# Reordering five queues and moving one operation to VectorE in a linear-attention and FP4 feed-forward kernel

## Chip, cores and metric

The kernel runs on one core of a Trainium2 chip. The metric is device time in microseconds (us), the median of several executions; lower is better.

## The reference

The input `x` has 32 x 256 rows of 128 numbers, 8192 rows in all. For each row on its own:

```
q, k, v = (x @ Wq), (x @ Wk), (x @ Wv)        # each 64 heads x 64
q = relu(q) * 64**-0.5;  k = relu(k)
kv  = sum over heads of outer(k, v)            # 64 x 64, of this row alone
out = (q @ kv) / (q @ sum_heads(k) + 1e-6)     # 64 x 64, flattened to 4096
x1  = layernorm(x + out @ Wo + bo)
# feed-forward, inputs and weights rounded to blocks of 16 in an FP4 grid
h   = silu(fp4(x1) @ fp4(w_gate).T) * (fp4(x1) @ fp4(w_up).T)     # 352 wide
y   = layernorm(x1 + fp4(h) @ fp4(w_down).T)
```

As the kernel has it, `out` is built from all pairs of heads of one row (the heads take the part of a sequence), after dividing by the norm, and each product is made of three bf16 matmuls (high x high, high x low, low x high), so every operand is split into a high part and a rest.

## The kernel before, in words

The 8192 rows are 64 tiles of 128. One iteration `n` works on five tiles at once, each at another stage. The names in the code: `t.front` (tile n: projections of v, k and q), `t.attend` (tile n-1: the per-row attention product), `t.mid` (tile n-2: the product with Wo), `t.back` (tile n-3: first layer norm, FP4 of x1, gate and up, FP4 of h), `t.end` (tile n-4: down product, second layer norm, store). There are 68 iterations. `front` is live in the first 64, `end` in the last 64.

Nothing is scheduled at run time. Each engine has an `iteration` function that lists its operations in order, and all waits are semaphores in that queue, so an operation that waits holds up all behind it on its engine:

- TensorE (PE): v0 to v3, transpose of the next x, k0 to k2, `h_transpose`, k3, `down`, q0, `out_group` 0, `k_sum`, out 1, `xq_transpose`, `gate_up`, q1, out 2 and 3, q2, out 4 and 5, two parts of Wo, q3, out 6, Wo, out 7, Wo. A projection chunk is 24 matmuls, an out group 24 shorter ones. Chunks and groups take turns in three PSUM slots, and each waits until the last user of its slot was read.
- ScalarE (ACT) takes high parts out of PSUM or SBUF (`v_hi`, `q_hi`, `o_hi`), copies q into the block diagonal buffer `q_bd` (`q_stay`, three copies), and copies transposed results (`hq_copy` takes what `h_transpose` made, and `down` waits for it).
- VectorE (DVE) computes the rests of v (`v_lo`), sums k over heads (`k_add` 1 to 3, then `k_fold` 0 to 2, each halving `k_acc`; TensorE's `k_sum` waits for the last), scales q by the k sums (`q_scale`), divides the out groups (`norm_o`, `recip`, `scale_o`), and does most of the layer norms and FP4 rounding.
- GpSimd (POOL) computes the rests of q and o (`q_lo`, `o_lo`), the reciprocal roots (`rstd_1`, `rstd_2`), one more copy into `q_bd` (`q_stay`), and the scaling back of the FP4 blocks (`x_back`, `h_back`).
- The queue of SyncE (SP) issues DMAs: half swaps of v, o and q between partition halves, loads and stores.

`scale_o(g)` waits for `o_lo(g - 2)` (two buffers `o32`), `x_one` on VectorE waits for `rstd_1` on GpSimd, and `v_lo(3)` stands behind `x_one`. Ahead of the tiles the weights are loaded and split: ScalarE writes the high part (`weight_hi`), VectorE the rest (`weight_lo`), and GpSimd makes the rest of Wo in one instruction (line 1054), which waits for the first tile's `k_fold` before it starts.

Of the kernel before, what the change touches and what calls it, by code (L numbers as in the profile page):

```python
# [28 lines left out]
ALU = mybir.AluOpType  # L29
# [3 lines left out]
P = 128  # L33
DIM = 128
# [3 lines left out]
T = 128  # L38
# [81 lines left out]
def attention_ffn(nc, x, wq, wk, wv, wo, bo, w_gate, w_up, w_down, out):  # L120
# [5 lines left out]
    with ctx:  # L126
# [28 lines left out]
        warm = sb("warm", [P, 1])  # L155
        consts = sb("consts", [P, 6])
        r1, x1, xm, xq = (sb(v, [T, DIM]) for v in ("r1", "x1", "xm", "xq"))
# [8 lines left out]
        mv1, mv2 = sb("mv1", [T, 2]), sb("mv2", [T, 2])  # L166
        small = sb("small", [T, 6])
        ve1, rs1, ve2, rs2, nm, nb = (small[:, i:i + 1] for i in range(6))

# [6 lines left out]
        def slot_cols(u):  # L176
# [45 lines left out]
        (s_hmax, s_hsc, s_hrs, s_hn, s_hm, s_hk, s_ht, s_hs, s_hq, s_hps, s_hqT, s_dn, s_x1b, s_r2, s_st2, s_agg2,  # L222
         s_ve2, s_rs2, s_nm, s_nb, s_yo, s_store) = (sem(f"s_{v}") for v in (
             "hmax hsc hrs hn hm hk ht hs hq hps hqT dn x1b r2 st2 agg2 ve2 rs2 nm nb yo store").split())

# [33 lines left out]
        def _(sp):  # L259
# [34 lines left out]
            def iteration(t):  # L294
                if t.attend:
                    sp.wait_ge(s_qlo, (t.n * NC))
                    q_move(1, 0)
                    q_move(1, 1)
                if t.mid:
                    groups, om = ((t.m + 1) * NG), [(t.m * 48 + 16 * i) for i in range(3)]  # L300
                    sp.wait_ge(s_ohi, groups)
                    sp.wait_ge(s_olo, groups)
                    move(o4[t.par], osw, s_oswap, om[0], 0)
                if t.front:
                    vm, chunks = [(t.n * 48 + 16 * i) for i in range(3)], ((t.n + 1) * NC)
                    sp.wait_ge(s_vhi, chunks)
                    sp.wait_ge(s_read["v"], chunks)
                    move(v4[t.par], vsw, s_vswap, vm[0], 0)
                if t.mid:
                    move(o4[t.par], osw, s_oswap, om[1], 1)  # L310
                if t.front:
                    move(v4[t.par], vsw, s_vswap, vm[1], 1)
                if t.mid:
                    move(o4[t.par], osw, s_oswap, om[2], 2)
                if t.live(-2):
                    sp.wait_ge(s_xps, t.n + 2)
                    sp.dma_start(x_in[:, :], x_t[bass.ts(t.n + 2, T), :]).then_inc(s_x, 16)
                if t.mid:
                    if t.back:
                        sp.wait_ge(s_r1, t.b + 1)  # L320
                    sp.dma_start(x_res[:, :], x_t[bass.ts(t.m, T), :]).then_inc(s_xres, 16)
                if t.front:
                    move(v4[t.par], vsw, s_vswap, vm[2], 2)
                if t.end:
                    sp.wait_ge(s_yo, t.e + 1)
                    sp.dma_start(out_t[bass.ts(t.e, T), :], y_out[:, :]).then_inc(s_store, 16)
                if t.front:
                    if t.attend:
                        sp.wait_ge(s_done["out"], ((t.o + 1) * NG))
                    else:  # L330
                        sp.wait_ge(s_clear, 2)
                    sp.wait_ge(s_qhi, ((t.n + 1) * NC))
                    q_move(0, 0)
                    q_move(0, 1)
# [169 lines left out]
        def _(act):  # L504
# [5 lines left out]
            def weight_hi(k):  # L510
# [8 lines left out]
            nc.scalar.copy(w_gu[:, :].rearrange("p (g n) -> p g n", g=2),  # L519
                           ps[:, GU_BANK:GU_BANK + 2, 0:FFN]).then_inc(s_ffnw, 1)  # L520
            def weight_o_hi():
                act.wait_ge(s_wload["o"], 32)
                nc.scalar.copy(w_o[:, 0, :], stage["o"]).then_inc(s_whi["o"], 1)
# [88 lines left out]

            def y(t):
                if t.end:
                    act.wait_ge(s_store, 16 * (t.e + 1))
                    act.wait_ge(s_nb, t.e + 1)
                    nc.scalar.activation(y_out[:, :], r2[:, :], ACT.Identity, bias=nb[:, 0:1],
                                         scale=rs2[:, 0:1]).then_inc(s_yo, 1)

            def o_hi(t, g):  # L620
# [12 lines left out]
            def iteration(t):  # L633
                v_hi(t, 0)
                v_hi(t, 1)
                v_hi(t, 2)
                if t.is_(0):
                    weight_hi("q")
                v_hi(t, 3)
                x_hi(t)  # L640
                k_first(t)
                if t.is_(0):
                    weight_o_hi()
                q_stay(t, 1, 0)
                q_stay(t, 0, 1)
                hq_copy(t)
                q_stay(t, 0, 0)
                k_sums(t)
                if t.is_(1):
                    down_weights()  # L650
                x1_keep(t)
                xq_copy(t)
                q_hi(t, 0)
                sigmoid(t)
                o_hi(t, 0)
                o_hi(t, 1)
                y(t)
                q_hi(t, 1)
                o_hi(t, 2)
                o_hi(t, 3)  # L660
                q_hi(t, 2)
                o_hi(t, 4)
                h_step(t)
                o_hi(t, 5)
                q_hi(t, 3)
                o_hi(t, 6)
                o_hi(t, 7)
# [11 lines left out]
        def _(dve):  # L679
# [3 lines left out]
            nc.vector.memset(consts[:, 4:5], 1.0)  # L683
            nc.vector.memset(consts[:, 5:6], -1.0)
            nc.vector.memset(consts[:, 1:2], EPS_LN).then_inc(s_consts, 1)
# [30 lines left out]

            def weight_lo(k):
                dve.wait_ge(s_whi[k], 1)
# [7 lines left out]
                last.then_inc(s_wlo[k], 1)  # L726

            weight_lo("v")
            weight_lo("k")

# [174 lines left out]
            def mean_2(t):  # L905
                if t.end:
                    nc.vector.bn_aggr(mv2[:, :], st2[:, :]).then_inc(s_agg2, 1)

            def gate_sig(t):
                if t.back:  # L910
                    dve.wait_ge(s_sig, t.b + 1)
                    nc.vector.tensor_tensor(sig[:, :], TB0[:, 0:FFN], sig[:, :], ALU.mult).then_inc(s_gs, 1)
# [44 lines left out]
            def iteration(t):  # L957
                residual_1(t)
                stats_1(t)
                before_mean_1(t)  # L960
                mean_1(t)
                v_lo(t, 0)
                v_lo(t, 1)
                v_lo(t, 2)
                if t.is_(0):
                    weight_lo("q")
                x_one(t)
# [12 lines left out]
                x_step(t)  # L980
                k_fold(t, 1)
                x_round(t)
                k_fold(t, 2)
                norm_o(t, 0)
                x_grid(t)
                recip(t, 0, 1)
                stats_2(t)
# [23 lines left out]
                h_top(t)  # L1011
                scale_o(t, 4)
                scale_o(t, 5)
                q_scale(t, 3)
# [14 lines left out]
        def _(pool):  # L1029
# [21 lines left out]
            nc.gpsimd.memset(vst[1][:, 1, :, :, HALF:VS], 0.0).then_inc(s_clear, 1)  # L1051
            pool.wait_ge(s_tree, 3)
            pool.wait_ge(s_whi["o"], 1)
# [34 lines left out]
            def rstd_2(t):  # L1088
                if t.end:
                    rstd(t.e, s_agg2, mv2, ve2, rs2, s_ve2, s_rs2)  # L1090
                    nc.gpsimd.tensor_tensor(nm[:, :], mv2[:, 0:1], consts[:, 5:6], ALU.mult).then_inc(s_nm, 1)
                    pool.wait_ge(s_rs2, t.e + 1)
                    pool.wait_ge(s_nm, t.e + 1)
                    nc.gpsimd.tensor_tensor(nb[:, :], nm[:, :], rs2[:, :], ALU.mult).then_inc(s_nb, 1)

            def q_stay(t):
# [6 lines left out]
                pool.wait_ge(s_qlo, t.n * NC)  # L1103
                if t.mid:
                    pool.wait_ge(s_olo, t.o * NG)
                if t.back:
                    pool.wait_ge(s_x1, t.b + 1)
                if t.end:
                    pool.wait_ge(s_hq, t.e + 1)
                held = qnat[64:128, 1, 1].rearrange("p k e s -> p k (e s)")  # L1110
# [16 lines left out]
            def h_back(t):  # L1127
                if t.end:
                    pool.wait_ge(s_hs, t.e + 1)
                    nc.gpsimd.tensor_tensor(blocks(h[:, :]), blocks(h[:, :]), per_block(hsc[:, 0, :], h[:, :]),  # L1130
                                            ALU.mult).then_inc(s_hq, 1)

            def iteration(t):
                rstd_1(t)
                h_back(t)
                q_stay(t)
# [7 lines left out]
                o_lo(t, 3)  # L1144
                x_bias(t)
                q_lo(t, 2)
                o_lo(t, 4)
                o_lo(t, 5)
                q_lo(t, 3)
                o_lo(t, 6)  # L1150
                o_lo(t, 7)

# [25 lines left out]
```

## Time and profile before

| | us |
|---|---|
| median of 3 runs | 2274.82 (2273.57 to 2275.15) |
| the profiled execution, its own time | 2273.57 |
| its span | 2271.8 |
| PE busy | 2051.0 (90%) |
| DVE busy | 1826.3 (80%) |
| POOL busy | 1692.1 (74%) |
| ACT busy | 1514.7 (67%) |

The span is what the hardware profiler saw of the program, 1.8 us less than the time of the same execution. Busy shares are means over the whole span; a timeline row has its start, its duration, engine and line, what it wrote and read, how many instructions are merged in it, and, in brackets, the idle time of the engine ahead of it with what ended that. A matmul's duration includes its way through the array; the next one starts some 0.03 to 0.06 us after it.

### The profile page before, as it was taken

How to read it: one execution, taken by the hardware profiler on the slowest of the kernel's cores; microseconds unless marked ns; L12 is line 12 of the kernel's file. 1: busy time of each engine (PE TensorE's matmuls, PEld its weight loads, DVE VectorE, ACT ScalarE, POOL GpSimd, SP SyncE). 2: the span in 40 equal slices, each digit the busy share in tenths (PEclk: the TensorE clock that was granted, in tenths of full speed). 3: DMA queues.
4: the chain of work that ended last, by engine and by line, in shares of the span. 5: the costliest groups of instructions: out<-in, count | busy, mean ns of one | idle time of the engine just before them, and what ended most of it. 6: DMA issues, size and time to landing. Idle time of an engine off the chain costs nothing.

```text
span 2271.8 us, 88368 instructions
## 1 busy us (share of the span) xinstructions
PE 2051.0 (90%) x37963; PEld 1961.6 (86%) x37963; DVE 1826.3 (80%) x3870; ACT 1514.7 (67%) x2698; POOL 1692.1 (74%) x2192
## 2 busy tenths in 40 slices
PE   4799999999999999999999999999999999999975
PEld 4788998898898898898898899898899899889874
DVE  6778888888888888888888888888888888888874
ACT  4566667766766766766776776776766676666661
POOL 4577787787787787787787778778778778778772
PEclk8999999999999999999999999999999999999996
DMA  6466656656756666756756765765765665665661
GB/s 194 99 132 148 140 128 143 144 130 138 150 126 135 149 132 132 158 126 132 158 126 133 152 131 129 155 134 126 152 136 126 149 140 127 145 145 126 140 130 33
DMA packets 523213, 308.29 MB, mean 136 GB/s; under 512 B 275590, under 2 KB 497734, under 8 KB 522310
## 3 DMA queue, kind: packets, MB, share of 16 engines
q1 hardware_dynamic: 522822, 302.65, 61.8%
q8 instruction: 298, 4.88, 0.9%
q14 instruction: 93, 0.76, 0.1%
HBM read 17.38 MB, written 4.19 MB: 9 GB/s over the span
## 4 chain that ended last, share of the span: by engine, by line
PE 55%; POOL 18%; issue 10%; ACT 9%; DVE 6%; DMA 1%; DVEq 0%; POOLq 0%; ACTq 0%; SPq 0%
PE ps L408 15%; PE ps L361 12%; PE ps L363 12%; PE ps L362 12%; POOL o_st L1074 8%; POOL q_nat L1064 7%; ACT q_bd L564 6%; PE ps L434 3%; DVE o L804 2%; ACT hqT L571 2%; DVE q L780 2%; POOL small L1082 2%; PE ps L445 1%; ACT ks L577 1%; POOL small L1080 1%
## 5 line engine op out<-in xcount | busy, mean ns | idle before, releaser
L1074 POOL TENSOR_TENSOR o_st<-o,o_st 128x256 bf16<-128x256 f32 x1024 | 660.8, 682 | 4.6 <-ACT o_st L630 4.6
L1064 POOL TENSOR_TENSOR q_nat<-q,q_nat 128x512 bf16<-128x512 f32 x512 | 591.1, 1179 | 32.3 <-ACT q_nat L597 32.3
L630 ACT CAST o_st<-o 128x256 bf16<-128x256 f32 x1024 | 358.4, 404 | 312.4 <-DVE o L804 308.8
L361 PE MATMUL ps<-v_st,q_bd 128*128 128x66 bf16 x4096 | 455.6, 198 | 52.2 <-DVE o L804 47.3
L361 PEld LDWEIGHTS ps<-v_st,q_bd 128*128 128x128 bf16 x4096 | 419.1, 114 | 71.2 <-DVE o L804 65.6
L804 DVE TENSOR_TENSOR o<-ps,rec 128x512 f32<-128x512 f32 x512 | 345.5, 685 | 140.3 <-POOL o_st L1074 134.6
L362 PE MATMUL ps<-v_st,q_bd 128*128 128x66 bf16 x4096 | 453.3, 197 | 0.0
L363 PE MATMUL ps<-v_st,q_bd 128*128 128x66 bf16 x4096 | 451.9, 196 | 0.0
L362 PEld LDWEIGHTS ps<-v_st,q_bd 128*128 128x128 bf16 x4096 | 417.0, 116 | 0.2 <-issue 0.2
L363 PEld LDWEIGHTS ps<-v_st,q_bd 128*128 128x128 bf16 x4096 | 416.3, 115 | 0.0
L597 ACT CAST q_nat<-q 128x512 bf16<-128x512 f32 x512 | 292.1, 617 | 146.2 <-DVE q L780 146.2
L408 PE MATMUL ps<-w_o,o_st 128*128 128x128 bf16 x6144 | 376.7, 220 | 3.4 <-DMA o_st<-swap 3.4
L763 DVE TENSOR_TENSOR v_st<-ps,v_st 128x1024 bf16<-128x1024 f32 x256 | 312.7, 1223 | 78.1 <-ACT v_st L540 64.1
L361 PE MATMUL ps<-xT,w_q 128*128 128x128 bf16 x2048 | 359.0, 220 | 8.2 <-DVE q L780 8.0
L564 ACT COPY q_bd<-q_nat 64x2048 bf16<-64x2048 bf16 x192 | 363.5, 1893 | 3.9 <-POOL q_nat L1064 0.8
L361 PE MATMUL ps<-xT,w_v 128*128 128x128 bf16 x2048 | 351.0, 220 | 12.5 <-DVE v_st L763 6.6
L363 PE MATMUL ps<-xT,w_q 128*128 128x128 bf16 x2048 | 358.8, 220 | 0.0
L362 PE MATMUL ps<-xT,w_q 128*128 128x128 bf16 x2048 | 358.7, 220 | 0.0
L408 PEld LDWEIGHTS ps<-w_o,o_st 128*128 128x128 bf16 x6144 | 352.2, 114 | 4.4 <-DMA o_st<-swap 4.4
L361 PE MATMUL ps<-xT,w_k 128*128 128x128 bf16 x2048 | 351.5, 220 | 0.3 <-DVE v_st L763 0.3
L362 PE MATMUL ps<-xT,w_k 128*128 128x128 bf16 x2048 | 351.4, 220 | 0.0
L363 PE MATMUL ps<-xT,w_k 128*128 128x128 bf16 x2048 | 351.3, 220 | 0.0
(128 smaller groups left out, 5307.7 us busy)
## 6 DMA issues: line engine op xcount, KB each, us to landing
q_bd<-q_nat SPq DMA_DIRECT2D x256, 256.0 KB, 3.9
swap<-v_st SPq DMA_DIRECT2D x64, 576.0 KB, 5.2
v_st<-v_st SPq DMA_DIRECT2D x64, 576.0 KB, 5.5
v_st<-swap SPq DMA_DIRECT2D x64, 576.0 KB, 5.3
swap<-o_st SPq DMA_DIRECT2D x64, 512.0 KB, 4.9
o_st<-o_st SPq DMA_DIRECT2D x64, 512.0 KB, 6.8
o_st<-swap SPq DMA_DIRECT2D x64, 512.0 KB, 5.5
x_in<-in_L_attn_x SPq DMA_DIRECT2D x64, 64.0 KB, 5.3
```

The costliest lines, as they stand in the source:

```text
L361: nc.tensor.matmul(dst, lhs(0), rhs(0), start=True, stop=False)
L362: nc.tensor.matmul(dst, lhs(0), rhs(1), start=False, stop=False)
L363: return nc.tensor.matmul(dst, lhs(1), rhs(0), start=False, stop=True)
L408: last = nc.tensor.matmul(Y, omat[t.par][:, lo, j // EB, :, j % EB], womat[:, lw, j, :], start=(j == 0 and k == 0), stop=(j == HALF - 1 an ...
L434: last = nc.tensor.matmul(DN, hqT[0:kn, c, :], w_dn[0:kn, c, :], start=(c == 0), stop=(c == len(DOWN) - 1))
L564: nc.scalar.copy(qbd[rows, l, :, a, e:e + HALF, :].rearrange("p k e s -> p k (e s)"), qnat[rows, l, a].rearrange("p k e s -> p k (e s)")). ...
L597: last = nc.scalar.copy(qnat[:, 0, a, :, c * EC:(c + 1) * EC, :], src[:, a])
L630: last = nc.scalar.copy(ost[1 - t.par][:, 0, :, a, g * G:(g + 1) * G, :], src[:, a])
L763: nc.vector.tensor_tensor(lo, slot_cols(("v", c)).rearrange("p e t -> p t e"), hi, ALU.subtract).then_inc(s_read["v"], 1)
L804: nc.vector.tensor_tensor(o32[:, g % OR, :].rearrange("p (s b e) -> p s b e", b=2, e=HALF), slot_cols(("out", g))[:, :, 0:PW].rearrange("p ...
L1064: last = nc.gpsimd.tensor_tensor(qnat[:, 1, a, :, e, :], src[:, a], qnat[:, 0, a, :, e, :], ALU.subtract)
L1074: last = nc.gpsimd.tensor_tensor(lo[:, :, a], src[:, a], hi[:, :, a], ALU.subtract)
```

## The change

Nothing is computed differently but the last step of the second layer norm, which is written `(r2 - mean) * rstd` on VectorE and no more `r2 * rstd + (-mean * rstd)` on ScalarE. The parts:

- **SP**: the first o swap is issued ahead of the two q moves, no longer behind them.
- **ACT**: `hq_copy` goes from third to second place among the three `q_stay` copies; `y` leaves; the high part of Wq is made ahead of the tiles.
- **DVE**: `v_lo(0)` goes ahead of `mean_1`; `norm_o(0)` goes ahead of `k_fold(2)` (and `x_round` behind it), `recip` ahead of `x_grid`; `y` is new, between `scale_o(4)` and `scale_o(5)`; the rest of Wq is made ahead of the tiles.
- **POOL**: the two small products `nm` and `nb` leave; `h_back` goes from behind the next iteration's `rstd_1` to between `o_lo(6)` and `o_lo(7)`; `q_lo(3)` goes behind `o_lo(7)`; `x_bias` goes behind `o_lo(5)`; `q_stay` waits for less; the rest of Wo no longer waits for the first tile's `k_fold`.

```diff
@@ SP
             def iteration(t):
-                if t.attend:
-                    sp.wait_ge(s_qlo, (t.n * NC))
-                    q_move(1, 0)
-                    q_move(1, 1)
                 if t.mid:
                     ...
                     move(o4[t.par], osw, s_oswap, om[0], 0)
+                if t.attend:
+                    sp.wait_ge(s_qlo, (t.n * NC))
+                    q_move(1, 0)
+                    q_move(1, 1)
@@ ACT
                            ps[:, GU_BANK:GU_BANK + 2, 0:FFN]).then_inc(s_ffnw, 1)
+            weight_hi("q")
-            def y(t):
-                if t.end:
-                    act.wait_ge(s_store, 16 * (t.e + 1))
-                    act.wait_ge(s_nb, t.e + 1)
-                    nc.scalar.activation(y_out[:, :], r2[:, :], ACT.Identity, bias=nb[:, 0:1],
-                                         scale=rs2[:, 0:1]).then_inc(s_yo, 1)
                 v_hi(t, 2)
-                if t.is_(0):
-                    weight_hi("q")
                 v_hi(t, 3)
                 ...
                 q_stay(t, 1, 0)
+                hq_copy(t)
                 q_stay(t, 0, 1)
-                hq_copy(t)
                 q_stay(t, 0, 0)
                 ...
                 o_hi(t, 1)
-                y(t)
                 q_hi(t, 1)
@@ DVE
-            def weight_lo(k):
+            for k in "vkq":
                 ...
+            def y(t):
+                if t.end:
+                    dve.wait_ge(s_rs2, t.e + 1)
+                    dve.wait_ge(s_store, 16 * (t.e + 1))
+                    nc.vector.scalar_tensor_tensor(out=y_out[:, :], in0=r2[:, :], scalar=mv2[:, 0:1],
+                                                   in1=rs2[:, 0:1].to_broadcast([T, DIM]), op0=ALU.subtract,
+                                                   op1=ALU.mult).then_inc(s_yo, 1)
                 before_mean_1(t)
+                v_lo(t, 0)
                 mean_1(t)
-                v_lo(t, 0)
                 v_lo(t, 1)
                 v_lo(t, 2)
-                if t.is_(0):
-                    weight_lo("q")
                 x_one(t)
                 ...
                 k_fold(t, 1)
+                norm_o(t, 0)
+                k_fold(t, 2)
                 x_round(t)
-                k_fold(t, 2)
-                norm_o(t, 0)
+                recip(t, 0, 1)
                 x_grid(t)
-                recip(t, 0, 1)
                 ...
                 scale_o(t, 4)
+                y(t)
                 scale_o(t, 5)
@@ POOL
-            pool.wait_ge(s_tree, 3)
             pool.wait_ge(s_whi["o"], 1)
             nc.gpsimd.tensor_tensor(w_o[:, 1, :], stage["o"], w_o[:, 0, :], ALU.subtract).then_inc(s_wlo["o"], 1)
                     rstd(t.e, s_agg2, mv2, ve2, rs2, s_ve2, s_rs2)
-                    nc.gpsimd.tensor_tensor(nm[:, :], mv2[:, 0:1], consts[:, 5:6], ALU.mult).then_inc(s_nm, 1)
-                    ...
-                    nc.gpsimd.tensor_tensor(nb[:, :], nm[:, :], rs2[:, :], ALU.mult).then_inc(s_nb, 1)
                 pool.wait_ge(s_qlo, t.n * NC)
-                if t.mid:
-                    pool.wait_ge(s_olo, t.o * NG)
                 if t.back:
+                    pool.wait_ge(s_rs1, t.b + 1)
                     pool.wait_ge(s_x1, t.b + 1)
-                if t.end:
-                    pool.wait_ge(s_hq, t.e + 1)
             def h_back(t):
-                if t.end:
-                    pool.wait_ge(s_hs, t.e + 1)
+                if t.back:
+                    pool.wait_ge(s_hs, t.b + 1)
             def iteration(t):
                 rstd_1(t)
-                h_back(t)
                 q_stay(t)
                 ...
                 o_lo(t, 3)
-                x_bias(t)
                 q_lo(t, 2)
                 o_lo(t, 4)
                 o_lo(t, 5)
-                q_lo(t, 3)
-                o_lo(t, 6)
-                o_lo(t, 7)
+                x_bias(t)
+                o_lo(t, 6)
+                h_back(t)
+                o_lo(t, 7)
+                q_lo(t, 3)
```

## Rows read from the trace of the kernel before

**Rows 1.** The page: busy us (share of the span) xinstructions of each engine

```profile
PE 2051.0 (90%) x37963; PEld 1961.6 (86%) x37963; DVE 1826.3 (80%) x3870; ACT 1514.7 (67%) x2698; POOL 1692.1 (74%) x2192
```

**Rows 2.** Who waited for whom: total us, times, longest us

```profile
PE ps L434 <- ACT hqT L571: 67.5, 64, 1.1
```

**Rows 3.** Timeline of ScalarE in steady state (line 577 twice gives the period)

```profile
1026.53 0.27 ACT L577 COPY ks<-ps 128x128 f32<-128x128 f32 x1 [1.72 <-PE ps L445]
...
1052.31 3.81 ACT L564 COPY q_bd<-q_nat 64x2048 bf16<-64x2048 bf16 x2
1056.14 0.59 ACT L571 COPY hqT<-ps 128x128 f32<-128x128 f32 x3
1056.76 1.90 ACT L564 COPY q_bd<-q_nat 64x2048 bf16<-64x2048 bf16 x1
1060.37 0.27 ACT L577 COPY ks<-ps 128x128 f32<-128x128 f32 x1 [1.72 <-PE ps L445]
...
1061.99 1.14 ACT L597 CAST q_nat<-q 128x512 bf16<-128x512 f32 x2 [0.41 <-DVE q L780]
```

**Rows 4.** Timeline of TensorE, same iteration

```profile
1053.87 0.50 PE L427 MATMUL ps<-ident,h 128*128 128x128 f32 x3
...
1058.90 0.19 PE L361 MATMUL ps<-v_st,q_bd 128*128 128x66 bf16 x1
...
1059.85 0.49 PE L445 MATMUL ps<-k_acc,both 128*128 128x128 f32 x2
...
1067.84 0.22 PE L361 MATMUL ps<-v_st,q_bd 128*128 128x66 bf16 x1 [0.42 <-DVE o L804]
```

**Rows 5.** Timeline of VectorE, same iteration

```profile
1050.78 0.34 DVE L843 SCALAR_TENSOR_TENSOR x<-r,mv,small 128x128 f32<-128x128 f32 x1
1051.04 1.22 DVE L763 TENSOR_TENSOR v_st<-ps,v_st 128x1024 bf16<-128x1024 f32 x1
...
1059.51 0.28 DVE L756 TENSOR_TENSOR k_acc<-k_acc 128x128 f32<-128x128 f32 x1
1059.89 0.17 DVE L788 TENSOR_SCALAR nrm<-ps 128x8 f32<-128x8 f32 x1
1059.97 0.28 DVE L889 TENSOR_TENSOR xq<-xq,xm 128x128 f32<-128x128 f32 x1
```

**Rows 6.** Timeline of GpSimd, same iteration

```profile
1049.42 0.55 POOL L1082 TENSOR_TENSOR small<-small,consts 128x1 f32<-128x1 f32 x1
1049.94 0.79 POOL L1130 TENSOR_TENSOR h<-h,hsc 128x352 f32<-128x352 f32 x1
...
1063.27 0.19 POOL L1094 TENSOR_TENSOR small<-small 128x1 f32<-128x1 f32 x1
1063.41 2.32 POOL L1064 TENSOR_TENSOR q_nat<-q,q_nat 128x512 bf16<-128x512 f32 x2
```

**Rows 7.** Timeline, VectorE and GpSimd around the quantising of w_down

```profile
62.39 3.70 POOL L1111 TENSOR_TENSOR q_bd<-q_nat,consts 64x2048 bf16<-64x2048 bf16 x1
...
62.66 3.81 DVE L708 TENSOR_TENSOR o_st<-o_st 128x352 f32<-128x352 f32 x1
```

**Rows 8.** Timeline of the start: ScalarE, GpSimd, VectorE

```profile
36.16 3.60 ACT L523 CAST w_o<-o_st 128x4096 bf16<-128x4096 f32 x1
...
42.74 7.96 POOL L1054 TENSOR_TENSOR w_o<-o_st,w_o 128x4096 bf16<-128x4096 f32 x1 [5.85 <-DVE k_acc L756]
...
43.53 1.23 DVE L780 SCALAR_TENSOR_TENSOR q<-ps,ks 128x1024 f32<-128x1024 f32 x1 [0.88 <-ACT ks L577]
...
57.08 1.23 DVE L780 SCALAR_TENSOR_TENSOR q<-ps,ks 128x1024 f32<-128x1024 f32 x1 [2.84 <-PE ps L363]
```

**Rows 9.** Timeline of the end: TensorE, VectorE, ScalarE

```profile
2205.62 0.22 PE L361 MATMUL ps<-v_st,q_bd 128*128 128x66 bf16 x1 [0.82 <-ACT q_bd L564]
...
2252.58 0.29 DVE L894 TENSOR_TENSOR r<-ps,x1b 128x128 f32<-128x128 f32 x1 [1.74 <-PE ps L434]
...
2269.31 0.49 ACT L617 ACTIVATE y_out<-r,small 128x128 f32<-128x128 f32 x1 [4.06 <-POOL small L1094]
```

More of the change, by code:

```diff
@@ L155, in attention_ffn @@
         warm = sb("warm", [P, 1])
-        consts = sb("consts", [P, 6])
+        consts = sb("consts", [P, 5])
         r1, x1, xm, xq = (sb(v, [T, DIM]) for v in ("r1", "x1", "xm", "xq"))
@@ L166, in attention_ffn @@
         mv1, mv2 = sb("mv1", [T, 2]), sb("mv2", [T, 2])
-        small = sb("small", [T, 6])
-        ve1, rs1, ve2, rs2, nm, nb = (small[:, i:i + 1] for i in range(6))
+        ve1, rs1, ve2, rs2 = (sb(v, [T, 1]) for v in ("ve1", "rs1", "ve2", "rs2"))
         ps = ctx.enter_context(nc.psum_tensor("ps", [P, 8, 512], F32))
@@ L222, in attention_ffn @@
         (s_hmax, s_hsc, s_hrs, s_hn, s_hm, s_hk, s_ht, s_hs, s_hq, s_hps, s_hqT, s_dn, s_x1b, s_r2, s_st2, s_agg2,
-         s_ve2, s_rs2, s_nm, s_nb, s_yo, s_store) = (sem(f"s_{v}") for v in (
-             "hmax hsc hrs hn hm hk ht hs hq hps hqT dn x1b r2 st2 agg2 ve2 rs2 nm nb yo store").split())
+         s_ve2, s_rs2, s_yo, s_store) = (sem(f"s_{v}") for v in (
+             "hmax hsc hrs hn hm hk ht hs hq hps hqT dn x1b r2 st2 agg2 ve2 rs2 yo store").split())
         PER = {"k": NC - 1, "v": NC, "q": NC, "out": NG}
@@ L683, in _ @@
             nc.vector.memset(consts[:, 4:5], 1.0)
-            nc.vector.memset(consts[:, 5:6], -1.0)
             nc.vector.memset(consts[:, 1:2], EPS_LN).then_inc(s_consts, 1)
@@ L726, in weight_lo @@
                 last.then_inc(s_wlo[k], 1)
-            weight_lo("v")
-            weight_lo("k")
             def down_quantise():
@@ L1090, in rstd_2 @@
                     rstd(t.e, s_agg2, mv2, ve2, rs2, s_ve2, s_rs2)
-                    nc.gpsimd.tensor_tensor(nm[:, :], mv2[:, 0:1], consts[:, 5:6], ALU.mult).then_inc(s_nm, 1)
-                    pool.wait_ge(s_rs2, t.e + 1)
-                    pool.wait_ge(s_nm, t.e + 1)
-                    nc.gpsimd.tensor_tensor(nb[:, :], nm[:, :], rs2[:, :], ALU.mult).then_inc(s_nb, 1)
             def q_stay(t):
```

## The prediction

> **What bounds the kernel now.** I read the page first: no engine is full, TensorE is at 90%, VectorE 80%, GpSimd 74% [rows 1]. That is no answer, so I read the timeline of each engine over one steady iteration. The period is the distance of two copies of the k sums: 1060.37 - 1026.53 = 33.84 us [rows 3]; times in the rows of steady state are all of this one iteration, and I write them as 58.90 for 1058.90. The reader is to look there for who holds whom, in order:
>
> - TensorE waits once an iteration for `hq_copy`: 67.5 us in 64 times, 1.05 us each [rows 2]. ScalarE is late with it since two `q_stay` copies (3.81 us) stand ahead; `h_transpose` was over at 53.87 + 0.50 = 54.37, the copy starts at 56.14 [rows 3, 4].
> - `out_group(0)` starts at 58.90, and the last `q_stay` ends at 56.76 + 1.90 = 58.66: only 0.24 us earlier [rows 3, 4].
> - `k_sum` starts at 59.85, as the last matmul of that group leaves; `k_fold(2)` was done at 59.51 + 0.28 = 59.79 [rows 4, 5].
> - From there: k sums on ScalarE 60.37, then VectorE's `q_scale(0)`, then `q_hi(0)` 61.99 to 63.13 [rows 3], and GpSimd's `q_lo(0)` at 63.41 [rows 6]. The small product `nb` ends at 63.27 + 0.19 = 63.46, so `q_lo(0)` comes at once behind it, some 0.2 us after `q_hi(0)` would have let it go.
> - From `q_lo(0)` on GpSimd runs without a gap to its `rstd_1`, and `out_group(4)` waits 0.42 us for a `scale_o` that waits for `o_lo(0)` [rows 4]. This stretch passes its start time on to TensorE, and TensorE on to the next iteration.
>
> So the cycle is: k0 to k2, `h_transpose`, ScalarE's copies, out 0, `k_sum`, `q_scale(0)`, `q_hi(0)`, `q_lo(0)`, `o_lo`, out 5, rest of TensorE's list.
>
> **The change part by part, in one steady iteration.**
>
> `hq_copy` one place forward. It can start at 54.42, takes 0.62 us to the next copy (56.14 to 56.76), and two `q_stay` follow (3.81): 54.42 + 0.62 + 3.81 = 58.85, and with 0.06 us for the semaphore `out_group(0)` starts at 58.91. It started at 58.90. The 1.05 us wait at `down` vanishes and comes back whole ahead of `out_group(0)`, since the same four copies are ahead of that group as before: 0.0 us.
>
> `norm_o(0)` ahead of `k_fold(2)`. This is the costly edit. `norm_o(0)` waits for the end of `out_group(0)`, and behind it in VectorE's queue now stands the fold that TensorE's next instruction waits for. Out 0 takes 0.95 us (58.90 to 59.85); `norm_o(0)` starts 0.04 us later (59.89), the next operation 0.08 us after that (59.97) [rows 5], the fold takes 0.28 and the semaphore 0.06 us: 58.91 + 0.95 + 0.04 + 0.08 + 0.28 + 0.06 = 60.32 for `k_sum`, 0.47 us later than 59.85. K sums, `q_scale(0)`, `xq_transpose` and `q_hi(0)` go with it; the last then ends at 63.60. The VectorE work in front (residual, folds 0 and 1) is no cover, it is done before out 0.
>
> `nm` and `nb` removed. `q_lo(0)` now waits for `q_hi(0)` alone and starts at 63.60 + 0.07 = 63.67 to 63.69, against 63.41: of 0.47 us lost, 0.2 is got back, 0.27 us stays. The scale_o behind it and out 5 move by as much: +0.27.
>
> `h_back` inside GpSimd's stretch, `q_lo(3)` last, `x_bias` later. GpSimd's `rstd_1` ended at 49.42 + 0.55 = 49.97, 0.8 us before `x_one` at 50.78 [rows 5, 6]. Now `h_back` (0.76 us to the next) stands ahead of it, and the stretch starts 0.27 later: `x_one` can go at about 51.05; the new `y` (below) and a short wait of `o_lo(6)` for ScalarE add 0.1 to 0.25. Say 51.25. `v_lo(3)` begins 0.26 behind it and takes 1.22: 52.73 plus 0.06. TensorE's k2, which needs that PSUM slot, starts one chunk (24 matmuls, 1.34 us) before 53.87, at 52.53, and with the +0.27 at 52.80. So all slack is used up; the two loops close at the same period, and where two equal loops meet each small delay counts: I add 0.04. The q moves leave when `q_lo(3)` ends, some 0.8 us before `x_one`, so at about 50.4 and 8.5 us ahead of out 0; queue SP holds them now behind the o swap, whose data GpSimd finishes first, and what follows them there, the v swap, waits for `v_lo(3)` in any case. The waits dropped or added in `q_stay` are on things done earlier. `h_transpose` never waits in steady state, before or after.
>
> `y` on VectorE. 0.34 us by its twin `x_one` [rows 5], in a place where VectorE waited for `o_lo(3)` anyway; `scale_o(5)` then comes 0.1 to 0.3 us later, and out 7 that waits for it has over 1 us. ScalarE gets 0.5 us free where it waits anyway. `v_lo(0)` ahead of `mean_1`, and the new places of `recip` and `x_round`, are 0 to 0.1 us, taken up by VectorE's waits for TensorE's chunks. Cost 0, bar the 0.04 above.
>
> Sum: +0.31 us for each of the 60 full iterations, 18.6 us. The three before them have no `rstd_2`, and so get nothing back: 3 x 0.47 = 1.4 us.
>
> **Start.** GpSimd's rest of Wo (7.96 us) waited for the folds and ran 42.74 to 50.70; the high part is there at 36.16 + 3.60 = 39.76 [rows 8]. It now starts at 39.8 and ends at 47.8. That looks like 2.9 us won. But the folds of the first tile begin at about 40.6, and VectorE can stand still under a long GpSimd instruction: a VectorE addition of 352 columns with both inputs in SBUF took 3.81 us, where one of 128 takes 0.28 [rows 5], and ended 0.38 us after GpSimd's instruction of 62.39 to 66.09 [rows 7]. `k_fold` is of that kind. Then the folds run 47.8 to 49.3, and `q_scale(0)` moves from 43.53 to 50.0. The later q chunks share one PSUM slot, three chunks and three `q_scale` in turn, each 2 us for the half clocked chunk and 1.2 to 1.3 for the scale: 50.0 + 3 x 3.4 = 60.2 for `q_scale(3)`, or 60.6 with the 2.8 us that the last chunk took; it was at 57.08. +3.5 us.
>
> The Trainium skill (SBUF — State Buffer, "Who interferes with whom") says that a VectorE instruction with two SBUF inputs contends with a GpSimd instruction that reads SBUF, and that whoever is second fully blocks. By it the start is +3.5 us, without it -2.9; the row of 3.81 us agrees with it.
>
> Splitting Wq ahead of the tiles (3.6 us ScalarE, 4.5 us VectorE) delays `v_lo(0)` by 4.5 us, but VectorE and TensorE both stood still there before, as the split came in the middle of the v chunks and the second x tile comes late. 0, or 1 us either way.
>
> **End.** In iteration 64 no projections hide anything. `q_lo(3)`, now the last of GpSimd's stretch, comes 3.3 us later (two `o_lo` of 1.3 and `h_back`), and ScalarE's copies wait for it; about half of that was idle time ahead of out 0 (2205.62 [rows 9]): +1.6, between 0 and 3.3. `h_back` ahead of `o_lo(7)` adds 0.8 to the last o swaps. Against it: the last `down` but one no longer waits for `h_back`, which frees 1.74 us of VectorE's wait, and the last `y` comes without two small products and ScalarE's 0.49 us, -0.65 [rows 9]. Net 0.
>
> Sum: 18.6 + 1.4 + 3.5 + 0 = +23.5 us on the profiled execution's own 2273.57 (span 2271.8 and 1.8 around it) gives 2297.1; that execution is 1.25 us under the median of 2274.82, so I say 2297.5.
>
> **Rivals.** A measurement of this kernel tells from no change what is over 0.2% (4.5 us).
>
> - *The hq wait is really won* (faster). If out 0 did not hang on ScalarE's last copy, TensorE would keep 1.05 us an iteration: less 0.27, 0.8 x 60 = -47 us, about 2230. For it: the largest wait of TensorE in the table goes [rows 2]. Against: the copies end 0.24 us before out 0 already [rows 3, 4]. It decides if the copies end more than 0.3 us earlier than I work out. Chance 6%.
> - *Slack takes the fold* (same). If `k_sum` came only some 0.2 us late, what `nb` gives back would cover it, and only start and end stay: 2272 to 2279. Against: 0.47 us is made of four row distances, two of which (0.95, 0.28) can't shrink. Chance 9%.
> - *GpSimd's loop is the longer* (slower still). If `y`, which reads two SBUF operands, and `h_back` push `x_one` by 0.2 us more than I take, k2 waits, and with it everything to out 0: +0.5 to +0.7 us an iteration, 2309 to 2320. Chance 18%.
> - *Forecast*, 67%: 2283 to 2308, the low end with the start at -2.9 and +0.15 an iteration.
>
> Range over these: 2278 to 2315. Faster 0.07, same 0.09, slower 0.84.
>
> **What would show it.** Right: no wait at `down`, a new one of about 1.0 us ahead of out 0 with ScalarE's `q_stay` named; a wait of 0.4 to 0.5 us at `k_sum` for `k_fold`; period 34.1 to 34.2; `q_lo(0)` released by ScalarE; first `k_fold` 7 us long. Wrong: a period under 34.0, waits at k2 for `v_lo(3)` of more than 0.1 us, or `out_group(0)` waiting for a DMA.

## The result: 4.2% slower, and the profile after

The changed kernel takes 2373.8 us (median of 4 runs, 2352.8 to 2376.55) against 2274.84 us: ratio 1.0419, interval 1.0367 to 1.047. I had said 2297.5 us and at most 2315. The direction was right; 99 us were lost instead of 23. The profiled execution took 2365.52 us, with a span of 2363.7 us. Ratios and intervals count fast runs only, medians count all: the one run counted slow (2400.39 us, experiment 4) is in its median and not in its ratio.

Who waited, after (total us, times, longest):

```profile
PE ps L360 <- ACT q_bd L564: 73.4, 64, 2.2
PE ps L360 <- DVE o L790: 66.9, 117, 2.6
PE ps L444 <- DVE k_acc L742: 37.4, 64, 8.6
...
PE ps L433 <- ACT hqT L571: 7.4, 4, 5.4
```

TensorE's 67.5 us wait for `hqT` [rows 2] is down to 7.4 us in 4 times, and 73.4 us for the `q_bd` copies ahead of out 0 stand in its place. `k_sum` now waits 37.4 us for the fold, 8.6 of them in the first tile. That is as forecast.
```profile
1039.64 0.69 DVE L790 TENSOR_TENSOR o<-ps,rec 128x512 f32<-128x512 f32 x1 [0.27 <-POOL o_st L1066]
1040.25 0.71 DVE L899 SCALAR_TENSOR_TENSOR y_out<-r,mv,rs 128x128 f32<-128x128 f32 x1
1040.91 0.69 DVE L790 TENSOR_TENSOR o<-ps,rec 128x512 f32<-128x512 f32 x1
...
1073.79 0.69 DVE L790 TENSOR_TENSOR o<-ps,rec 128x512 f32<-128x512 f32 x1 [0.28 <-POOL o_st L1066]
1074.40 4.22 DVE L899 SCALAR_TENSOR_TENSOR y_out<-r,mv,rs 128x128 f32<-128x128 f32 x1
1078.54 0.68 DVE L790 TENSOR_TENSOR o<-ps,rec 128x512 f32<-128x512 f32 x1
```

and GpSimd's timeline beside the second:

```profile
1072.37 2.58 POOL L1066 TENSOR_TENSOR o_st<-o,o_st 128x256 bf16<-128x256 f32 x4
1074.91 2.31 POOL L1056 TENSOR_TENSOR q_nat<-q,q_nat 128x512 bf16<-128x512 f32 x2
1077.16 1.31 POOL L1066 TENSOR_TENSOR o_st<-o,o_st 128x256 bf16<-128x256 f32 x2
1080.04 1.31 POOL L1066 TENSOR_TENSOR o_st<-o,o_st 128x256 bf16<-128x256 f32 x2 [1.57 <-ACT o_st L623]
```

`y` starts 0.6 us after `scale_o(4)` both times. The first gets in where GpSimd goes over from `o_lo(3)` to `q_lo(2)`, and takes 0.71 us. The second misses that place, waits through `q_lo(2)` and `o_lo(4)`, and ends at 1078.62, 0.15 us after GpSimd's last instruction at 1078.47, when GpSimd has nothing left to do: `o_lo(5)` waits for `o_hi(5)`, that for `scale_o(5)`, and that stands behind `y`. `x_one` of the same form, done while GpSimd is idle, takes 0.34 us [rows 5].

What a long `y` does to TensorE, in the same iteration:

```profile
1079.27 0.22 PE L360 MATMUL ps<-v_st,q_bd 128*128 128x66 bf16 x1 [1.82 <-DVE o L790]
...
1090.72 0.23 PE L360 MATMUL ps<-xT,w_k 128*128 128x128 bf16 x1 [0.26 <-DVE v_st L749]
```

Out 7 waits 1.82 us for `scale_o(5)`, which stood behind `y`, and k2 waits 0.26 us for `v_lo(3)`. Both waits are there behind each of the 20 long `y` (1.4 to 1.8 and 0.25 to 0.38 us).

Of the 64 `y` in the trace, 20 take 4.2 us. The distances of the k sums' copies on ScalarE from the fifth on give the whole account, against 33.84 us before. They fall into three kinds only when TensorE's granted clock is read beside them:

| after, 59 periods | number | mean us |
|---|---|---|
| no long `y`, full clock (1.00, 2.4 GHz) throughout | 22 | 34.16 |
| with a long `y` | 20 | 36.59 |
| no long `y`, but some 3 us at the half clock (0.50, 1.2 GHz) | 17 | 35.05 |

16 of the 17 stand right behind a period with a long `y`. The one behind the `y` shown (period, then the stretch of it; us, busy us of the engines, PEclk, DMA share, GB/s), and what it does to the first matmuls of `gate_up`, which take 0.83 us in the iteration before:

```profile
1060.50:1097.10 36.60, 32.01 (x593) 30.39 (x594) 31.85 (x62) 22.96 (x41) 25.88 (x32) 1.00 0.61 131
1099.16:1102.57 3.41, 2.96 (x25) 2.18 (x22) 2.76 (x7) 1.76 (x6) 1.82 (x4) 0.50 0.82 176
```

```profile
1063.83 0.83 PE L459 MATMUL ps<-w_gu,xqT 128*128 128x352 f32 x2 [0.45 <-ACT xqT L587]
...
1100.90 1.51 PE L459 MATMUL ps<-w_gu,xqT 128*128 128x352 f32 x2 [0.45 <-ACT xqT L587]
```

In the kernel before the granted clock is 1.00 from 180 to 2177 us.

59 periods together are 82.3 us longer than before; up to the fifth k sums it is 10.2 us (190.60 against 180.38), behind the last one -0.6. Sum 91.9, the difference of the spans. So the undisturbed period is the one forecast (34.15), and the rest comes with `y`: 20 x 2.43 = 49 us from the waits, and 17 x 0.89 = 15 us from the half clock that followed 16 times. In the case shown TensorE stood still for 1.82, 0.26, 1.12 and 0.46 us between the long `y` and the fall of the clock; without a long `y` only the last two are there, and of the 20 periods that neither have one nor follow one a single one shows the half clock. Why four of the 20 were not followed by a fall is not shown.

TensorE after, same stretch as [rows 4], shows the two steps that made the 34.16:

```profile
1060.50 0.22 PE L360 MATMUL ps<-v_st,q_bd 128*128 128x66 bf16 x1 [1.12 <-ACT q_bd L564]
...
1061.96 0.49 PE L444 MATMUL ps<-k_acc,both 128*128 128x128 f32 x2 [0.46 <-DVE k_acc L742]
```

### The profile page after: what moved, and what is told of

Its sections match the earlier page's. It is cut to its first block, busy times and chain, and to the rows that moved or that the text cites. A ratio compares the mean times of both kernels' runs of the same rounds, so it can differ in the third digit from the quotient of the medians.

```text
span 2363.7 us, 88235 instructions
## 1 busy us (share of the span) xinstructions
PE 2079.3 (88%) x37963; PEld 1977.0 (84%) x37963; DVE 1937.1 (82%) x3933; ACT 1489.2 (63%) x2634; POOL 1676.8 (71%) x2064
## 4 chain that ended last, share of the span: by engine, by line
PE 46%; POOL 18%; ACT 16%; DVE 13%; issue 6%; DMA 1%; DVEq 0%; ACTq 0%; SPq 0%; POOLq 0%
PE ps L360 11%; ACT q_bd L564 11%; PE ps L362 10%; PE ps L361 10%; PE ps L407 10%; POOL o_st L1066 8%; POOL q_nat L1056 8%; DVE q L766 4%; DVE o L790 3%; ACT q_nat L597 2%; PE ps L444 1%; PE ps L459 1%; ACT hqT L571 1%; DVE v_st L749 1%; PE ps L426 1%
## 5 line engine op out<-in xcount | busy, mean ns | idle before, releaser
L360 PE MATMUL ps<-v_st,q_bd 128*128 128x66 bf16 x4096 | 462.9, 200 | 139.5 <-ACT q_bd L564 73.4
L361 PE MATMUL ps<-v_st,q_bd 128*128 128x66 bf16 x4096 | 459.4, 199 | 0.0
L362 PE MATMUL ps<-v_st,q_bd 128*128 128x66 bf16 x4096 | 458.3, 198 | 0.0
L360 PE MATMUL ps<-xT,w_v 128*128 128x128 bf16 x2048 | 352.1, 221 | 20.6 <-DVE v_st L749 14.6
L360 PE MATMUL ps<-xT,w_k 128*128 128x128 bf16 x2048 | 352.0, 220 | 5.3 <-DVE v_st L749 5.3
L361 PE MATMUL ps<-xT,w_v 128*128 128x128 bf16 x2048 | 352.2, 221 | 0.0
L362 PE MATMUL ps<-xT,w_v 128*128 128x128 bf16 x2048 | 352.2, 221 | 0.0
```

What stands on the lines that cost most here:

```text
L360: nc.tensor.matmul(dst, lhs(0), rhs(0), start=True, stop=False)
L361: nc.tensor.matmul(dst, lhs(0), rhs(1), start=False, stop=False)
L362: return nc.tensor.matmul(dst, lhs(1), rhs(0), start=False, stop=True)
```

## The experiments

Two theories of the surplus of some 60 to 70 us: **port**, `y` waits for GpSimd and sometimes misses its place; **orders**, the new places of `h_back`, `q_lo(3)` and the fold make the uneven periods, and `y` only shows them. The first four tell them apart.

**1. y back on ScalarE, all else changed.**

```diff
 # from the changed kernel
-                y(t)                      # VectorE, between scale_o(4) and scale_o(5)
+                y(t)                      # ScalarE, behind o_hi(1); nm and nb on GpSimd again
```

> The changed kernel with y back on ScalarE and nm, nb back on GpSimd, all other edits kept. Port theory (y has two SBUF inputs, waits for GpSimd, and when it misses one gap it waits for several GpSimd instructions): no long y, even periods of about 34.3 us (0.47 us over 33.84, as nb gives nothing back), with 10 us more at the start: 2305 to 2318 us. Rival (the new orders of h_back, q_lo(3) and the fold make the uneven periods, and y only shows them): periods still reach 36 us, time over 2340 us.

2316.16 us, ratio 1.0182 (1.0167 to 1.0197). Median period 34.35, the largest 35.25; the five over 35 are those with a stretch at the half clock. Port theory.

**2. y on VectorE, where GpSimd is idle.**

```diff
 # from the changed kernel, VectorE (the store on SP follows)
                 x_recip(t)
+                if t.end and t.e:
+                    y(t.e - 1)
                 x_norm(t)
                 residual_2(t)
...
                 scale_o(t, 4)
-                y(t)
+                if t.end and t.e == NT - 1:    # the last tile's y stays where it was
+                    y(t.e)
                 scale_o(t, 5)
```

> The changed kernel with y still on VectorE in the same form, but done one iteration later, ahead of x_norm, where GpSimd stands idle; the store follows it. Port theory: every y takes 0.34 us, all periods 34.1 to 34.2 us, 2298 to 2310 us. Rival (orders): uneven periods stay, over 2340 us.

2302.78 us, ratio 1.0123 (1.0108 to 1.0138); every period past the start 34.1 to 34.5 and at full clock, and the `y` instruction in the trace (duration ns, min/median/max):

```profile
L901 DVE SCALAR_TENSOR_TENSOR y_out<-r,mv,rs x64: 298/301/350, 223.4 to 2300.4; 128x128 f32<-128x128 f32 x64
```

The same instruction on the same engine, half an iteration later: 71 us are gone.

**3. GpSimd gives way.**

```diff
 # from the changed kernel, GpSimd
+                if t.end:
+                    pool.wait_ge(s_yo, t.e + 1)
                 q_lo(t, 2)
```

> The changed kernel with one wait more: GpSimd waits for y ahead of q_lo(2), so that it leaves a gap there. Port theory: y takes 0.5 to 0.75 us each time and never 4.2 us; GpSimd loses 0.2 to 0.3 us an iteration; 2302 to 2320 us. Rival (orders): no change, about 2370 us.

2306.49 us, ratio 1.0142 (1.0125 to 1.0159). The place of `y` is unchanged and so are all orders; GpSimd only waits, 0.23 us each time (the instruction's durations in ns, and below them who waited for it, total us and times):

```profile
L899 DVE SCALAR_TENSOR_TENSOR y_out<-r,mv,rs x64: 341/700/711, 202.2 to 2301.7; 128x128 f32<-128x128 f32 x64
...
  POOL q_nat L1056: 13.7, 60
```

An added wait makes the kernel 67 us faster. It is the strictest of the tests, since nothing moved. The half clock is left in one period of 59.

**4. The kernel before with y alone on VectorE.**

```diff
 # from the kernel before
-                y(t)                      # ScalarE
+                y(t)                      # VectorE, between scale_o(4) and scale_o(5); nm, nb gone
```

> The kernel before with y alone moved to VectorE between scale_o(4) and scale_o(5), nm and nb gone. Port theory: long y of 4.2 us appear here too in some iterations, each costing 2.5 to 3.5 us; over 2285 us. Rival (y only suffers in the new order): y at most 0.7 us, and with nb gone 0.2 us less an iteration, 2260 to 2272 us.

2367.65 us, ratio 1.0381 (1.0322 to 1.044). This part alone loses nearly as much as the whole change. 26 of 64 `y` are long, and longer than in the changed kernel, 4.63 us, since `x_bias` is one more GpSimd instruction in the row (VectorE, then GpSimd):

```profile
1152.93 4.63 DVE L905 SCALAR_TENSOR_TENSOR y_out<-r,mv,small 128x128 f32<-128x128 f32 x1
```

```profile
1151.55 1.95 POOL L1075 TENSOR_TENSOR o_st<-o,o_st 128x256 bf16<-128x256 f32 x3
1153.45 0.45 POOL L1116 TENSOR_TENSOR x_res<-x_res,bo_b 128x128 f32<-128x128 f32 x1
1153.87 2.30 POOL L1065 TENSOR_TENSOR q_nat<-q,q_nat 128x512 bf16<-128x512 f32 x2
1156.12 1.29 POOL L1075 TENSOR_TENSOR o_st<-o,o_st 128x256 bf16<-128x256 f32 x2
1158.99 1.31 POOL L1075 TENSOR_TENSOR o_st<-o,o_st 128x256 bf16<-128x256 f32 x2 [1.57 <-ACT o_st L623]
```

Its undisturbed periods are 33.63 us: the 0.2 us of `nb`, as worked out. Those with a long `y` are 36.06 us at full clock (6) and 37.62 with a stretch at the half clock (19), so the same wait of 2.43 us is in both kernels, and the half clock costs more here.

**5. Is it the second SBUF input?** `y` as an instruction that reads one SBUF tensor.

```diff
 # from the changed kernel, VectorE
-                    nc.vector.scalar_tensor_tensor(out=y_out[:, :], in0=r2[:, :], scalar=mv2[:, 0:1],
-                                                   in1=rs2[:, 0:1].to_broadcast([T, DIM]), op0=ALU.subtract,
-                                                   op1=ALU.mult).then_inc(s_yo, 1)
+                    nc.vector.tensor_scalar(y_out[:, :], r2[:, :], mv2[:, 0:1], rs2[:, 0:1], ALU.subtract,
+                                            ALU.mult).then_inc(s_yo, 1)
```

> The changed kernel with y as a tensor_scalar (mean and rstd as two scalars per partition, one SBUF tensor read instead of two), in the same place. If it is the second SBUF input that makes y wait for GpSimd, y takes 0.2 to 0.35 us, periods 34.1 us, about 2302 us. If any VectorE form that takes the shared path waits (as h_scale, a tensor_scalar, took 0.57 us instead of 0.17), long y stay: 2340 us or more.

2374.14 us, ratio 1.0421 (1.0406 to 1.0437): no help, 25 long `y`.

```profile
L899 DVE TENSOR_SCALAR y_out<-r,mv,rs x64: 336/637/4168, 201.5 to 2367.8; 128x128 f32<-128x128 f32 x64
```

So a second full tensor from SBUF is not the condition; an f32 tensor_scalar from SBUF to SBUF, with mean and rstd as scalars per partition, waits in the same way. The Trainium skill (SBUF — State Buffer, "Who interferes with whom") has both: two SBUF inputs contend with a GpSimd instruction that reads SBUF, and `tensor_scalar` can enter a 2-port mode that contends too. Both runs agree with that, as far as it says who waits for whom. The runs show that `y` waits for GpSimd's instructions; that what they share is a port is the account of the Trainium skill (same section), and no run here isolates it.

**6. The fold alone.**

```diff
 # from the kernel before, VectorE
                 k_fold(t, 1)
+                norm_o(t, 0)
+                k_fold(t, 2)
                 x_round(t)
-                k_fold(t, 2)
-                norm_o(t, 0)
+                recip(t, 0, 1)
                 x_grid(t)
-                recip(t, 0, 1)
```

> The kernel before with only norm_o(0) ahead of k_fold(2), and x_round and recip as in the change. My working: k_sum 0.47 us later and nothing to give it back, period 34.31 us, 60 x 0.47 + 1.4 = 29.6 us: 2300 to 2308 us, with a wait of 0.45 us at k_sum. Rival (TensorE's later waits take it up): within 5 us of before.

2304.37 us, ratio 1.0121 (1.0105 to 1.0136), period 34.30 (forecast 34.31). The wait stands where the working put it, and is as large:

```profile
1041.67 0.49 PE L445 MATMUL ps<-k_acc,both 128*128 128x128 f32 x2 [0.46 <-DVE k_acc L756]
```

**7. The start, both edits, and the one of Wo alone.**

```diff
 # from the kernel before: both runs
-            pool.wait_ge(s_tree, 3)
 # and in the first also
+            weight_hi("q")                # ScalarE, ahead of the tiles
-                if t.is_(0):
-                    weight_hi("q")
+            weight_lo("q")                # VectorE, ahead of the tiles
-                if t.is_(0):
-                    weight_lo("q")
```

> The kernel before with only the two edits of the start: Wq split ahead of the tiles, and the rest of Wo without the wait for k_fold. Theory from the changed kernel's trace: 9 to 10 us more at the first k sums, one fold of 7 us, 2282 to 2286 us. Rival (that delay came from other edits, or is caught up): under 2279 us.

> The kernel before with only the rest of Wo no longer waiting for the first tile's k_fold. My working: the first folds wait for a GpSimd instruction of 8 us, first k sums 6.5 us later, 3.5 us left at the end: 2276 to 2281 us. Rival (the rest of Wo is simply earlier): 2.9 us less, 2270 to 2273 us.

2280.73 us for both (ratio 1.0018, 1.0009 to 1.0028; 10 runs) and 2280.95 us for Wo alone (1.0016, 1.0007 to 1.0026; 10 runs), against 2276.6 us beside them. Wo alone, VectorE and GpSimd:

```profile
40.54 7.04 DVE L756 TENSOR_TENSOR k_acc<-k_acc 128x512 f32<-128x512 f32 x3
...
48.77 1.23 DVE L780 SCALAR_TENSOR_TENSOR q<-ps,ks 128x1024 f32<-128x1024 f32 x1 [1.18 <-ACT ks L577]
```

```profile
38.31 7.95 POOL L1053 TENSOR_TENSOR w_o<-o_st,w_o 128x4096 bf16<-128x4096 f32 x1 [2.06 <-ACT w_o L523]
```

The three folds, 1.48 us of work in the kernel before, take 7.04 and end at 47.58, 1.3 us behind the end of GpSimd's instruction at 46.26. `q_scale(0)` is 5.2 us later than in [rows 8], and of that some 4 us last to the end (I had 6.5 and 3.5; GpSimd's instruction starts at 38.31 here and not at 39.8, as ScalarE's high part of Wo was ready earlier). In the profiled run of both edits the first k sums come at 53.0, 4.6 us later still, but the medians do not tell the two kernels apart: the Wq edit costs the end nothing that these runs can show, though the profiled span is 2.8 us longer.

**8. GpSimd's new order alone**, with SP's and the changed waits of `q_stay`.

```diff
 # from the kernel before, GpSimd
-                h_back(t)                 # behind rstd_1, of tile n-4
...
-                x_bias(t)                 # behind o_lo(3)
...
-                q_lo(t, 3)                # ahead of o_lo(6)
+                x_bias(t)                 # behind o_lo(5)
                 o_lo(t, 6)
+                h_back(t)                 # of tile n-3
                 o_lo(t, 7)
+                q_lo(t, 3)
```

> The kernel before with only GpSimd's new order (h_back between o_lo(6) and o_lo(7), q_lo(3) last, x_bias later, the waits of q_stay) and the order of SP that goes with it. My working: x_one 0.5 us later, its slack 0.2 to 0.3 us short of that at v_lo(3) and k2, so 0 to 0.2 us an iteration: 2272 to 2288 us. Rival (q_move or out 0 now waits for the late q_lo(3)): a DMA or q_bd wait at out 0 and over 2290 us.

2274.96 us, ratio 0.9993 (0.9983 to 1.0002), median period 33.83 (33.71 to 34.15): it costs nothing where no other edit delays GpSimd's row.

**9. A version that beats both.** From experiment 2: `y` on VectorE in GpSimd's idle window, on the kernel before, and then with `hq_copy` in second place too.

```diff
 # from the kernel before: nm, nb and ScalarE's y gone, VectorE:
                 x_recip(t)
+                if t.end and t.e:
+                    y(t.e - 1)           # the last tile's y behind scale_o(4)
                 x_norm(t)
 # the second run also, ScalarE:
                 q_stay(t, 1, 0)
+                hq_copy(t)
                 q_stay(t, 0, 1)
-                hq_copy(t)
```

> The kernel before with nm and nb gone and y on VectorE, one iteration later ahead of x_norm, where GpSimd is idle and VectorE waited 0.35 us for down. Port theory with my working of nb: no long y, period 33.6 us, 60 x 0.2 = 12 us less: 2258 to 2266 us, faster than both. Rival (y in front of the folds delays k_sum as norm_o did): period 33.9 us or more, 2275 to 2285 us.

> The fastest kernel so far (y on VectorE in the idle window, nm and nb gone, all else as before) with hq_copy in second place as in the change. My working: the wait at down goes and comes back ahead of out 0, no gain: within 3 us of it, 2260 to 2267 us. Rival (the hq wait is really won once nb is gone): 1 us an iteration, under 2215 us.

The first: 2263.7 us, ratio 0.9941 (0.9925 to 0.9956), period 33.63. The second: 2257.4 us, 0.9909 (0.9894 to 0.9924), period 33.48, the fastest kernel of the study. It is 6 us better than the first, where I expected nothing. TensorE and VectorE of the second:

```profile
1053.30 0.22 PE L362 MATMUL ps<-v_st,q_bd 128*128 128x66 bf16 x1 [1.12 <-ACT q_bd L565]
1054.13 0.47 PE L446 MATMUL ps<-k_acc,both 128*128 128x128 f32 x2
```

```profile
1051.82 0.29 DVE L889 TENSOR_TENSOR r<-ps,x1b 128x128 f32<-128x128 f32 x1
...
1053.57 0.29 DVE L749 TENSOR_TENSOR k_acc<-k_acc 128x128 f32<-128x128 f32 x1
```

The wait for `hqT` did turn into one of 1.12 us ahead of out 0, as worked out. But `residual_2` stands ahead of the folds on VectorE and no longer waits for `down`. The last fold is done at 1053.86, 0.27 us ahead of `k_sum`, which now starts 0.83 us after out 0 and not 0.95 [rows 4]. So in the kernel before `k_sum` was held by the fold (59.79 against 59.85) for about 0.12 us, which I had read as the length of out 0.

## Why the prediction was wrong, point by point

- **The failed step: "`y` on VectorE ... Cost 0, bar the 0.04 above".** It was costed by its twin `x_one`, 0.34 us, "in a place where VectorE waited for `o_lo(3)` anyway", with 0.1 to 0.3 us for `scale_o(5)` behind it and no term for a wait of `y` itself. In place it takes some 0.7 us in most iterations and 4.2 us in 20 of 64, and out 7, whose slack of over 1 us was to cover it, waits up to 1.82 us. It costs about 70 us: 2373.8 against 2302.78 with `y` in the idle window, and 2306.49 with GpSimd giving way. The twin ran while GpSimd was idle; that made it no twin. And the hole was there only because GpSimd was at work, on the `o_lo(3)` that VectorE waited for (its row in the kernel before is below). The evidence lay in the rows I used for the start: an addition held up for the whole of a GpSimd instruction [rows 7]. I applied it to `k_fold` and not to `y`, which I only named as a reader of two SBUF operands in a rival. The runs show that such a gap is not always got, and that a lost one can cost the whole row of instructions until GpSimd runs dry. The half clock behind the long waits, some 15 us of the 64, was in no term and no rival either.

```profile
1039.31 0.69 DVE L804 TENSOR_TENSOR o<-ps,rec 128x512 f32<-128x512 f32 x1 [0.57 <-POOL o_st L1074]
```

- **The third rival** (GpSimd's loop the longer) came nearest, as it named `y`'s operands, but its mechanism, k2 waiting 0.2 us more for `x_one`, was the small part: k2 waits 0.26 us behind a long `y` only, so the sign that I gave for being wrong did show, while out 7 waits 1.82. Its 2309 to 2320 us were too low by 50.
- **`norm_o(0)` ahead of `k_fold(2)`**: right. Forecast 0.47 us at `k_sum`, a wait of 0.46 in the changed kernel and alone; 28 us alone. Alone, `k_sum` starts 1.42 us behind out 0 against 0.95 before, which is the 0.47. But the 0.95 itself was set by the fold and was not the length of out 0, as experiment 9 shows; that did no harm here, as both sides of the difference had it.
- **`nm` and `nb`**: right, 0.2 us an iteration (33.63 in both runs without them, against 33.84).
- **`hq_copy`**: the wait moved as I said, 1.05 us at `down` to 1.12 us at out 0. Its worth was missed by 0.15 us an iteration; in the changed kernel that gain can't show, as `norm_o(0)` holds the last fold anyway.
- **`h_back`, `q_lo(3)`, `x_bias`, SP's order**: 0 alone, as against the 0.04 us an iteration that I added for equal loops; in the changed kernel they were not tested apart.
- **Sum of the steady state without `y`**: forecast 34.15, measured 34.16, and 34.13 with `y` in the idle window.
- **Start**: sign and mechanism right for Wo (7 us fold, +4 us instead of +3.5). In the changed kernel the first k sums came at 52.8, against 43.2, and 10.2 us of delay were left at the fifth tile, where the sum had 4.9 (3.5 and three steps of 0.47 of the fold order). So this term was too small by 5 us in the profiled run; the split of Wq, put at nothing, goes with 4.6 us at the first k sums (experiment 7), though the medians there show none of it at the end.
- **End**: forecast 0, measured -0.6 behind the last k sums.
- Whether a given `y` gets the place between `o_lo(3)` and `q_lo(2)` stays open: the two shown start alike to 0.01 us, 0.61 us behind `scale_o(4)`. What decides it was not tested.

## What to carry to other kernels

The forms of VectorE instruction measured here, `tensor_tensor` and `scalar_tensor_tensor` with both inputs in SBUF and an f32 `tensor_scalar` from SBUF to SBUF, have no duration of their own while GpSimd works through a row of instructions: take the price of one from a row beside a busy GpSimd, and its worst case as GpSimd's whole row, not as one instruction. A place where VectorE waits for GpSimd is the worst of holes for them. Put such operations where GpSimd waits for something, or make GpSimd wait for them; here one more wait made the kernel 67 us faster. Look for such an instruction by durations of one form that lie far apart (341, 702 and 4234 ns as least, median and most), as a table of waits does not name it. And when a wait moves but its end point stays, look for what stood in the queue behind the old place before calling it worthless.

## What the runs showed of the hardware that was not expected

- In the long case shown VectorE was passed over at four boundaries of GpSimd's row (ahead of `q_lo(2)`, between its two instructions, ahead of `o_lo(4)`, between its two) in 4.22 us, and its instruction ended 0.15 us after GpSimd ran dry. The same four were passed in all 20 long cases, and five in the 26 of experiment 4. With a semaphore wait on GpSimd's side the turn was got 60 times of 60.
- Whenever it came in beside GpSimd's row, short or long, `y` ended 0.145 to 0.153 us behind the end of a GpSimd instruction (60 of 60), and 0.08 to 0.09 us as a `tensor_scalar`, but for one case of 0.11.
- Not every VectorE instruction from SBUF to SBUF waits: the batch norm statistics of `r` (`bn_stats`, 128x128 f32) took 0.294 to 0.299 us in all 64 cases, 63 of them beside a GpSimd instruction. `h_scale`, a `tensor_scalar` of 128x22, took 0.17 us in the kernel before and 0.57 in the changed one (medians), in another place beside GpSimd's row.
- The same place gave 0.7 us or less (43 times), 4.2 us (20) and one of 1.2 us in the trace of the changed kernel. Its runs lie 1.0% apart (2352.8 to 2376.55 us), three of experiment 4 1.3% (2348.18 to 2377.59) and the fourth beyond them, where the kernel before stays within 0.1 to 0.4%. But the runs of experiment 5, with 25 long `y`, stay within 0.15%, so that the chance of each turn makes the scatter is likely and not shown.
- 16 of the 17 stretches at the half clock in steady state began 24.4 to 25.0 us behind the start of a long `y`. The kernel before, and the one with `y` in the idle window, have none. Long waits of `y` are not needed for it: experiment 1, with `y` on ScalarE and the wait for the fold, has five.
